# A linear-attention stage with the keys' feature map and the level sum on GpSimd, a compact state, and the next tile's scores moved ahead

## Chip, cores and metric

One core of one Trainium2 chip. The kernel is one program of some 21,700 instructions that computes a whole two-layer model step; the metric is the device time of one execution in microseconds (us), lower is better. The order of the instructions is written out by hand on each engine (TensorE, VectorE, ScalarE, GpSimd, and SyncE for transfers), and engines wait for each other on counted semaphores.

## The reference, cut to what matters

The model has four sublayers on `x` of 2 x 1024 tokens by 128: an attention layer, a mixture of experts, a delta-rule attention and a mixing layer, each behind a layer norm and added to `x`. The change lies in the first. It mixes a local attention with a global linear attention that is summed over five levels: the keys and values themselves and their causal means over blocks of 2, 4, 8 and 16 tokens, each mean multiplied with a small matrix of its level.

```python
def _phi(x):
    return jax.nn.elu(x) + 1.0

def chunked_causal_linear_attention(q, k, v, chunk=128):
    ...
        kv_scan = jnp.cumsum(kv_c, axis=2)
        out = jnp.einsum('bhcd,bhde->bhce', qc, s_kv) + jnp.einsum('bhcd,bhcde->bhce', qc, kv_scan)
        norm = jnp.sum(qc * s_k[:, :, None, :], axis=-1, keepdims=True) + jnp.sum(qc * jnp.cumsum(kc, axis=2), axis=-1, keepdims=True)
        out = out / jnp.maximum(norm, EPS)
...
glob = chunked_causal_linear_attention(q, k, v, chunk=chunk_size)
for lvl in range(num_levels):
    block = 2 ** (lvl + 1)
    k_lvl = causal_block_mean(k, block) @ haar_Wk[lvl].T
    v_lvl = causal_block_mean(v, block) @ haar_Wv[lvl].T
    glob = glob + scale_w[lvl] * chunked_causal_linear_attention(q, k_lvl, v_lvl, chunk=chunk_size)
```

There are 16 heads of 8 dimensions. The feature map is elu(x) + 1, that is max(x, 0) + min(exp(x), 1).

## The kernel before

The stages follow each other: layer norm and projections, local attention, linear attention, the gate and output projection, the experts, the delta rule, the mixing layer. The linear stage works on 16 tiles (`j`) of 128 tokens, in two sequences of eight tiles, each tile in two chunks (`c`) of 64 tokens.

For a tile, TensorE (`linear_pe`) does

- seven preparations of the next tile (`prep_pe`, L436): projections of keys and values of five levels, transposed or not, into PSUM banks 6 and 7;
- the state of each chunk (`state`, L540): feature-mapped keys times values, added up in PSUM banks 4 and 5, one matmul of 144 columns (16 heads of 8 dimensions and a one for the norm) for each level; only the blocks in which the key's head is the value's head are wanted;
- the scores of each level (`scores`, L550), keys against queries, 4 matmuls of 512 columns into banks 0 and 1, one bank for each half of the heads;
- the values of each level and half (`values`, L565, ten in a tile): 16 small matmuls of the masked scores with the values into banks 2 and 3, with, ahead of the first half of each level, the carried-in product of the queries with the state of the chunks before (L576).

Per level, the scores of the next level stand ahead of the values of this one, and preparations are strewn in between. At the end of a tile come the values 8 and 9, then the next tile's first state, then its first scores.

VectorE (`linear_dve`, L618) multiplies the scores with a causal mask out of PSUM (`mask`, L640), ten times a tile, takes the state out of PSUM with the wanted blocks kept (`state`, L630, two instructions), finishes a tile (`finish`: maximum L649, reciprocal L651, reweighting L653, quotient L659), sums the five levels of the tile before (`collect`, L665) and finishes the keys' feature map of the next tile in three pieces (`prep_dve`, L527). ScalarE (`prep_act`, L483) writes exp(keys) (L503) and max(keys, 0) (L504) of these pieces, and the values (L513, L515). GpSimd has nothing to do in this stage; after it, it subtracts the global from the local result in four pieces (L1539), of which each waits for the level sums of its tiles and for all values.

TensorE starts the first tile when the feature map and the values of that tile are there; after the stage it runs 20 filler matmuls (`keep_warm`, L293), waits for the level sums and the first difference, and turns the differences (L1458).

A state that starts a sequence overwrites its PSUM bank, all others add. The buffers: keys and values twice (`KF`, `V9`), masked scores four times (`AT`), states four times (`SB`).

## Time and profile before

| what | value |
|---|---|
| median of 2 runs | 949.35 us (947.49 and 951.22) |
| the profiled execution's own time | 953.65 us |
| its span, first to last instruction | 951.8 us |
| mean granted TensorE clock | 0.837 |
| busy share of the span: TensorE, VectorE, ScalarE, GpSimd | 70%, 68%, 40%, 30% |
| chain that ended last, largest shares | TensorE 56%, VectorE 22%, issue 13% |

Times in the profile are from the start of the span. "PE" is TensorE's matmuls and "PEld" its weight loads, "DVE" VectorE, "ACT" ScalarE, "POOL" GpSimd; "PS" is PSUM, "arena" the large SBUF buffer that most tiles share, "C" the constants. A float32 matmul of the program appears as two instructions. A row of the timeline merges instructions of one line that follow each other: its time is from the first's start to the last's end, and ends of matmuls are modelled, so that the start of the next row is the better measure of what a batch costs. Brackets give the idle time of the engine ahead of the row and who ended it. The granted clock of TensorE has two levels, 1.00 (2.4 GHz) and 0.50 (1.2 GHz).

### The profile page before, as it was taken

What the parts mean: (1) busy time and instruction counts of PE and PEld (TensorE: products, weight loads), DVE (VectorE), ACT (ScalarE), POOL (GpSimd) and SP (SyncE); (2) the same over time, 40 slices, a digit from 0 to 9 for tenths busy, and PEclk for the clock granted to TensorE, in tenths of its full rate; (3) what the DMA queues carried; (4) which work ended last, traced back from release to release, by engine and by line L of the source; (5) the groups of instructions that cost most, each with busy time, mean ns of one, the idle gap of its engine ahead of it and who ended that gap; (6) DMA issues with size and microseconds to landing.
All of it is one profiled execution on the core that took longest, in us unless ns stands there. A gap on an engine that the chain in (4) does not pass through costs nothing.

```text
span 951.8 us, 21693 instructions
## 1 busy us (share of the span) xinstructions
PE 670.2 (70%) x9058; PEld 487.6 (51%) x9058; DVE 643.7 (68%) x1263; ACT 379.8 (40%) x905; POOL 286.6 (30%) x276
## 2 busy tenths in 40 slices
PE   3899999999999999999998789986500000000586
PEld 2688886676666776666766655564400000000474
DVE  6377773466665666655652764346999999899876
ACT  2566665423233332333303311226475454444034
POOL 6555664000000000000002000310387878788310
PEclk9999999999999999999979769998655555555587
DMA  5100000000000000000000004000000000000001
GB/s 182 22 8 11 14 14 13 1 2 2 12 3 2 2 12 3 2 1 2 2 1 2 1 1 90 1 1 1 2 0 0 1 0 0 1 0 0 1 1 44
DMA packets 8065, 10.97 MB, mean 12 GB/s; under 512 B 1296, under 2 KB 5648, under 8 KB 7840
## 3 DMA queue, kind: packets, MB, share of 16 engines
q1 hardware_dynamic: 7968, 9.60, 3.9%
q8 instruction: 71, 1.16, 0.5%
q14 instruction: 26, 0.21, 0.1%
HBM read 6.41 MB, written 1.08 MB: 8 GB/s over the span
## 4 chain that ended last, share of the span: by engine, by line
PE 56%; DVE 22%; issue 13%; POOL 4%; ACT 3%; DMA 1%; DVEq 0%; SPq 0%; POOLq 0%; ACTq 0%
PE PS L584 8%; PE PS L560 7%; PE PS L459 5%; PE PS L355 4%; PE PS L343 3%; PE PS L329 3%; PE PS L576 3%; PE PS L546 3%; PE PS L707 3%; DVE arena L640 2%; PE PS L466 2%; PE PS L720 2%; PE PS L293 2%; DVE arena L1257 2%; DVE arena L1265 1%
## 5 line engine op out<-in xcount | busy, mean ns | idle before, releaser
L640 DVE TENSOR_TENSOR arena<-PS,C 128x512 f32<-128x512 f32 x160 | 105.4, 685 | 100.8 <-PE PS L560 100.7
L924 PE MATMUL PS<-arena 64*64 64x8 f32 x112 | 8.4, 256 | 196.6 <-DVE arena L1309 192.7
L1041 ACT ACTIVATE arena<-arena 128x128 f32<-128x128 f32 x256 | 81.8, 390 | 94.6 <-DVE arena L1265 94.6
L924 PEld LDWEIGHTS PS<-arena 64*64 64x64 f32 x112 | 7.1, 213 | 199.4 <-DVE arena L1277 194.2
L1539 POOL TENSOR_TENSOR arena<-arena 128x512 f32<-128x512 f32 x4 | 4.9, 1269 | 340.8 <-PE PS L584 340.8
L560 PE MATMUL PS<-arena 64*64 64x512 f32 x640 | 89.7, 632 | 7.9 <-DVE arena L640 7.9
L584 PE MATMUL PS<-arena 128*64 128x18 f32 x2560 | 89.0, 212 | 0.0
L1127 POOL TENSOR_TENSOR arena<-arena 128x1024 f32<-128x1024 f32 x32 | 75.2, 2349 | 42.1 <-DVE arena L1265 42.1
L584 PEld LDWEIGHTS PS<-arena 128*64 128x64 f32 x2560 | 85.7, 141 | 0.5
L417 POOL TENSOR_TENSOR arena<-arena 128x512 f32<-128x512 f32 x64 | 66.5, 1039 | 53.1 <-DVE arena L400 50.7
L490 ACT ACTIVATE arena<-PS 128x512 f32<-128x512 f32 (+1 forms) x48 | 23.5, 524 | 137.6 <-PE PS L461 85.5
L391 DVE TENSOR_TENSOR arena<-PS,C 128x512 f32<-128x512 f32 x64 | 43.8, 686 | 23.9 <-PE PS L329 23.9
L576 PEld LDWEIGHTS PS<-arena 128*64 128x64 f32 x640 | 27.1, 138 | 53.5 <-issue 40.5
L1257 DVE TENSOR_REDUCE arena<-arena 128x64 f32<-128x576 f32 x64 | 48.2, 753 | 7.0 <-DVE arena L1253 0.5
L425 ACT ACTIVATE arena<-PS 128x512 f32<-128x512 f32 x64 | 38.2, 597 | 34.7 <-PE PS L343 32.8
L546 PE MATMUL PS<-arena 128*128 128x144 f32 x320 | 49.9, 305 | 1.9 <-ACT arena L515 1.9
L1265 DVE TENSOR_TENSOR arena<-arena,PS 128x512 f32<-128x512 f32 x64 | 44.0, 688 | 5.6
L1259 DVE TENSOR_TENSOR PS<-arena,PS 128x512 f32<-128x512 f32 x64 | 44.5, 696 | 2.2
L1253 DVE TENSOR_TENSOR arena<-arena,PS 128x512 f32<-128x512 f32 x64 | 44.0, 687 | 2.4
L546 PEld LDWEIGHTS PS<-arena 128*128 128x128 f32 x320 | 42.8, 197 | 3.0 <-issue 2.1
L400 DVE TENSOR_REDUCE arena<-arena 128x4 f32<-128x512 f32 x64 | 43.2, 676 | 0.0
L808 POOL TENSOR_TENSOR arena<-arena 128x512 f32<-128x512 f32 x8 | 10.1, 1265 | 109.4 <-ACT arena L858 109.4
(251 smaller groups left out, 1551.1 us busy)
## 6 DMA issues: line engine op xcount, KB each, us to landing
W<-wpack SPq DMA_DIRECT2D x1, 2532.5 KB, 10.7
arena<-arena SPq DMA_DIRECT2D x128, 16.0 KB
arena<-carry_in SPq DMA_DIRECT2D x4, 512.0 KB, 8.4
X<-x SPq DMA_DIRECT2D x4, 256.0 KB, 3.6
out<-X SPq DMA_DIRECT2D x4, 256.0 KB, 2.3
C<-cpack SPq DMA_DIRECT2D x1, 529.0 KB, 6.4
wk<-wkT SPq DMA_DIRECT2D x1, 64.0 KB, 11.0
wv<-wvT SPq DMA_DIRECT2D x1, 64.0 KB, 11.3
```

What stands on the lines that cost most here:

```text
L417: e.tensor_tensor(s, s, rowmax[:, u % 4, :].rearrange("p (h o) -> p h o", o=1).to_broadcast([P, 4, P]), ALU.subtract).then_inc(c_sub, 1)
L459: mm = lambda c, a, b: e.matmul(bank[:, c * P:(c + 1) * P], a, b, start=True, stop=True, skip_group_check=True)
L546: m = e.matmul(bank_of(STATE, l), KF[j % 2][:, 1, l, :], V9[j % 2][:, c, l, :], start=first, stop=True, skip_group_check=True)
L560: m = e.matmul(PS[CH * c:CH * c + CH, hh, :], KF[j % 2][r, 0, l, CH * c:CH * c + CH], qbd[(j // 4) % 2][r, 8 * hh:8 * hh + 8, t0:t0 + CH], ...
L576: e.matmul(bank_of(OUT, l, slice(CH * p, CH * p + CH))[:, c * HE // 2:(c + 1) * HE // 2], qf[:, t0:t0 + CH], SB[:, k % 4, l, :].rearrange( ...
L584: m = e.matmul(bank_of(OUT, l, r).rearrange("p (c a e) -> p c a e", c=2, e=DE)[:, :, hd // 2, :], AT[n % 4][:, h * CH:(h + 1) * CH], V9[j ...
L640: e.tensor_tensor(AT[n % 4].rearrange("p (h t) -> p h t", h=8), PS[:, n % 2, :].rearrange("p (h t) -> p h t", h=8), tri.to_broadcast([P, 8 ...
L1041: e.activation(Ra[:, cols], Rs[(t - 1) % 4][:, cols], ACT.Copy, scale=alp[:, t, h:h + 1]).then_inc(l_Ra, 1)
L1127: e.tensor_tensor(rq.rearrange("p (n c d) -> p n c d", c=2 * DH, d=DH), ring_[:, r0 * RC:(r0 + 2) * RC].rearrange("p (n c d) -> p n c d", ...
L1257: e.tensor_reduce(rx, rkb[par], AX, ALU.add).then_inc(l_x, 1)
L1259: e.tensor_tensor(state(ro), bc(rx.rearrange("p (h c o) -> p h c o", h=LH, o=1), [P, LH, 2 * DH, DH]), keys_at(2, t), ALU.mult).then_inc(l ...
L1265: e.tensor_tensor(Rs[t % 4], Ra, ro, ALU.add).then_inc(l_R, 1)
```

## The change

Five edits of the linear stage:

- the feature map's last step goes from VectorE, where one instruction took the minimum and added, to GpSimd, where it takes two (`prep_phi`);
- the sum over the five levels goes to GpSimd as three additions instead of one reduction (`collect`); the quotient buffer is single, so the quotient of a tile now waits for the level sum of the tile before (`d_glob`);
- the state in PSUM is compact: 20 matmuls in place of 5 for a chunk, each of 32 rows of keys against the 36 columns of the four heads that these rows hold, and one VectorE instruction of 720 elements in place of two of 432 and 288 brings it back to the block form, by a repeated read of PSUM and a mask that holds 1 in the wanted blocks (`gmask`);
- the carried-in product is done for three levels at once ahead of values 0 and for two levels ahead of values 6;
- the first scores of the next tile go ahead of values 9, and its first two masks ahead of the finish of this tile.

```diff
-        def prep_dve(e, j, i):
+        def prep_phi(e, j, i):
 ...
-            e.scalar_tensor_tensor(kf, ephi[:, i, 0:n].rearrange("p (l n) -> p l n", n=P), 1.0, kf,
-                                   ALU.min, ALU.add).then_inc(d_phi, 1)
+            e.tensor_scalar(ephi[:, i, 0:n], ephi[:, i, 0:n], 1.0, None, ALU.min).then_inc(d_min, 1)
+            e.wait_ge(d_min, 3 * j + i + 1)
+            e.tensor_tensor(kf, kf, ephi[:, i, 0:n].rearrange("p (l n) -> p l n", n=P), ALU.add).then_inc(d_phi, 1)
...
             def state(j, c):
...
+                first = j % (NT // NB) == 0 and c == 0
                 for l in range(LV):
-                    first = j % (NT // NB) == 0 and c == 0 and l in (0, 3)
-                    m = e.matmul(bank_of(STATE, l), KF[j % 2][:, 1, l, :], V9[j % 2][:, c, l, :],
-                                 start=first, stop=True, skip_group_check=True)
+                    for g in range(4):
+                        m = e.matmul(PS[32 * g:32 * g + 32, 4, 4 * DE * l:4 * DE * (l + 1)],
+                                     KF[j % 2][:, 1, l, 32 * g:32 * g + 32], V9[j % 2][:, c, l, 4 * DE * g:4 * DE * (g + 1)],
+                                     start=(first and l == 0), stop=True, skip_group_check=True)
...
-                if hh == 0:
+                if s in (0, 6):
+                    bk, a, b = OUT[s // 6]
                     for c in range(2):
                         k = 2 * j + c
-                        e.wait_ge(d_Sb, 2 * k)
+                        e.wait_ge(d_Sb, k)
...
+            scores(0, 0)
             for j in range(NT):
                 state(j, 0)
-                scores(j, 0)
...
                     values(j, 2 * l)
+                    if l + 1 == LV and j + 1 < NT:
+                        e.wait_ge(d_phi, 3 * (j + 2))
+                        e.wait_ge(d_v9, 4 * (j + 2))
+                        scores(j + 1, 0)
                     values(j, 2 * l + 1)
                     if l == 2:
                         state(j, 1)
...
+                e.wait_ge(d_div, 4 * j + 4)
+                if j >= 1:
+                    e.wait_ge(d_glob, j)
...
+            mask(0, 0)
+            mask(0, 1)
+            for j in range(NT):
+                if j > 0:
+                    finish(j - 1)
+                state(j, 0)
+                for s in range(2, 10):
+                    mask(j, s)
+                    if s == 7:
+                        state(j, 1)
+                if j + 1 < NT:
+                    mask(j + 1, 0)
+                    mask(j + 1, 1)
+            finish(NT - 1)
+
+        def linear_pool(e):
+            def collect(j):
                 e.wait_ge(d_quo, 2 * j + 2)
-                e.tensor_reduce(glob[:, j, :], quo.rearrange("p l n -> p n l"), AX, ALU.add).then_inc(d_glob, 1)
+                e.tensor_tensor(quo[:, 0:2, :], quo[:, 0:2, :], quo[:, 2:4, :], ALU.add).then_inc(d_half, 1)
...
+                e.tensor_tensor(quo[:, 0, :], quo[:, 0, :], quo[:, 1, :], ALU.add).then_inc(d_half, 1)
...
+                e.tensor_tensor(glob[:, j, :], quo[:, 0, :], quo[:, 4, :], ALU.add).then_inc(d_glob, 1)
...
             for j in range(NT):
-                state(j, 0)
...
-                finish(j)
+                for i in range(3):
+                    prep_phi(e, j, i)
+                if j >= 2:
+                    collect(j - 2)
+            collect(NT - 2)
             collect(NT - 1)
```

What stands in a row on TensorE at the end of a tile, before: from the second state (L546) over the last preparation (L459), the scores of the last level (L560), the carried-in products (L576) and values (L584) to the next tile's first state, its scores and its first preparation (L461).

```order
L546 MATMUL PS<-arena 128x144 x5
L459 MATMUL PS<-arena,C 128x128 x3
L560 MATMUL PS<-arena 64x512 x4
L576 MATMUL PS<-arena 64x72 x4
L584 MATMUL PS<-arena 64x2x9 x16
L576 MATMUL PS<-arena 64x72 x4
L584 MATMUL PS<-arena 64x2x9 x16
L546 MATMUL PS<-arena 128x144 x5
L560 MATMUL PS<-arena 64x512 x4
L461 MATMUL PS<-wk,hT 128x512
```

And the same place now (L549 is the state, L461 and L463 the preparations, L564 the scores, L581 the carried-in product, L589 the values):

```order
L549 MATMUL PS<-arena 32x36 x20
L461 MATMUL PS<-arena,C 128x128 x3
L564 MATMUL PS<-arena 64x512 x4
L581 MATMUL PS<-arena 64x2x72 x4
L589 MATMUL PS<-arena 64x2x9 x24
L564 MATMUL PS<-arena 64x512 x4
L589 MATMUL PS<-arena 64x2x9 x8
L549 MATMUL PS<-arena 32x36 x20
L463 MATMUL PS<-wk,hT 128x512
```

The scores have moved from behind the next tile's first state to ahead of the last eight values; the state now stands directly ahead of the first preparation.

VectorE at the same boundary, before: the last mask, the finish (L649 to L659), the next tile's state (L630), two masks, the level sum (L665), masks, and between the later masks the feature map (L527).

```order
L640 TENSOR_TENSOR arena<-PS,C 128x512
L649 TENSOR_SCALAR arena<-PS 128x48
L649 TENSOR_SCALAR arena<-PS 128x32
L651 RECIPROCAL arena<-arena 128x80
L653 TENSOR_TENSOR arena<-arena,hsw 128x80
L659 TENSOR_TENSOR arena<-PS,arena 128x384
L659 TENSOR_TENSOR arena<-PS,arena 128x256
L630 TENSOR_TENSOR arena<-PS,C 128x432
L630 TENSOR_TENSOR arena<-PS,C 128x288
L640 TENSOR_TENSOR arena<-PS,C 128x512 x2
L665 TENSOR_REDUCE arena<-arena 128x128
L640 TENSOR_TENSOR arena<-PS,C 128x512 x5
```

And now (L645 mask, L635 state, L654 to L666 finish):

```order
L635 TENSOR_TENSOR arena<-PS,gmask 128x720
L645 TENSOR_TENSOR arena<-PS,C 128x512 x4
L654 TENSOR_SCALAR arena<-PS 128x48
L654 TENSOR_SCALAR arena<-PS 128x32
L656 RECIPROCAL arena<-arena 128x80
L658 TENSOR_TENSOR arena<-arena,hsw 128x80
L666 TENSOR_TENSOR arena<-PS,arena 128x384
L666 TENSOR_TENSOR arena<-PS,arena 128x256
L635 TENSOR_TENSOR arena<-PS,gmask 128x720
L645 TENSOR_TENSOR arena<-PS,C 128x512 x6
```

Of the four masks ahead of the finish, two are the next tile's; the state that follows the finish moved behind them, and feature map and level sum are gone from this engine.

GpSimd at the end of the stage now (before, nothing stood there but the four subtractions, now L1561): the last pieces of the feature map (L529, L531), the level sums of the last three tiles, and the subtractions behind them.

```order
L529 TENSOR_SCALAR arena<-arena 128x512
L531 TENSOR_TENSOR arena<-arena 128x512
L692 TENSOR_TENSOR arena<-arena 128x256
L694 TENSOR_TENSOR arena<-arena 128x128
L696 TENSOR_TENSOR arena<-arena 128x128
L692 TENSOR_TENSOR arena<-arena 128x256
L694 TENSOR_TENSOR arena<-arena 128x128
L696 TENSOR_TENSOR arena<-arena 128x128
L692 TENSOR_TENSOR arena<-arena 128x256
L694 TENSOR_TENSOR arena<-arena 128x128
L696 TENSOR_TENSOR arena<-arena 128x128
L1561 TENSOR_TENSOR arena<-arena 128x512 x4
```

All four subtractions stand behind the level sum of the last tile, where three of them used to run ahead of it.

## Rows read from the trace of the kernel before

**Rows 1.** Busy us (instructions) by engine in two stretches, PEclk, DMA share, GB/s

```profile
196.00:483.00 287.00, 280.27 (x4100) 197.88 (x4098) 181.30 (x337) 90.85 (x238) 0.00 (x0) 1.00 0.02 4
485.20:498.80 13.60, 13.60 (x153) 9.98 (x154) 3.91 (x7) 0.00 (x0) 0.00 (x0) 0.50 0.01 2
```

**Rows 2.** Timeline of one tile, TensorE: start, us, engine, line, operation

```profile
315.49 1.49 PE L546 MATMUL PS<-arena 128*128 128x144 f32 x10
...
316.91 1.09 PE L560 MATMUL PS<-arena 64*64 64x512 f32 x8
...
319.93 1.09 PE L560 MATMUL PS<-arena 64*64 64x512 f32 x8 [0.42 <-DVE arena L640]
...
320.95 0.49 PE L576 MATMUL PS<-arena 128*64 128x72 f32 x8
...
321.26 1.06 PE L584 MATMUL PS<-arena 128*64 128x18 f32 x32
...
330.28 1.49 PE L546 MATMUL PS<-arena 128*128 128x144 f32 x10
...
331.61 0.83 PE L459 MATMUL PS<-arena,C 128*128 128x128 f32 x6
...
336.02 1.49 PE L546 MATMUL PS<-arena 128*128 128x144 f32 x10
```

**Rows 3.** The page's costliest groups: the scores' row (busy, mean ns, idle before)

```profile
L560 PE MATMUL PS<-arena 64*64 64x512 f32 x640 | 89.7, 632 | 7.9 <-DVE arena L640 7.9
```

**Rows 4.** Timeline of the same tile, VectorE

```profile
315.61 0.30 DVE L649 TENSOR_SCALAR arena<-PS 128x48 f32<-128x48 f32 x2 [0.75 <-PE PS L584]
...
317.72 0.96 DVE L630 TENSOR_TENSOR arena<-PS,C 128x432 f32<-128x432 f32 x2
...
318.60 1.27 DVE L640 TENSOR_TENSOR arena<-PS,C 128x512 f32<-128x512 f32 x2
...
321.05 1.29 DVE L640 TENSOR_TENSOR arena<-PS,C 128x512 f32<-128x512 f32 x2
```

**Rows 5.** VectorE's groups by form, the state's two instructions

```profile
L630 DVE TENSOR_TENSOR arena<-PS,C 128x432 f32<-128x432 f32 x30 | 18.0, 602 | 10.4 <-PE PS L546 10.4
L630 DVE TENSOR_TENSOR arena<-PS,C 128x288 f32<-128x288 f32 x30 | 13.4, 446 | 0.0
```

**Rows 6.** Timelines of other stages, TensorE: alternating array halves; loads of 32 columns

```profile
566.31 1.09 PE L727 MATMUL PS<-C,arena 128*64 128x128 f32 x16
...
646.56 4.01 PEld L904 LDWEIGHTS PS<-W,hT 128*32 128x32 f32 x128 [0.76 <-issue]
```

**Rows 7.** GpSimd's groups by form, operations of other stages

```profile
L1150 POOL TENSOR_TENSOR arena<-arena 128x128 f32<-128x128 f32 x32 | 13.4, 419 | 0.1
...
L1523 POOL TENSOR_SCALAR arena<-arena 128x512 f32<-128x512 f32 x4 | 5.8, 1485 | 0.2 <-ACT arena L1563 0.2
```

**Rows 8.** Timeline of the first tile's start, and of ScalarE within a later tile

```profile
166.88 1.03 DVE L527 SCALAR_TENSOR_TENSOR arena<-arena 128x512 f32<-128x512 f32 x2 [9.43 <-ACT arena L504]
...
170.70 2.35 PE L546 MATMUL PS<-arena 128*128 128x144 f32 x10 [1.91 <-ACT arena L515]
...
329.43 0.49 ACT L504 ACTIVATE arena<-PS 128x384 f32<-128x384 f32 x1
```

**Rows 9.** Timeline of the last tile and the end of the stage

```profile
484.13 1.09 PE L560 MATMUL PS<-arena 64*64 64x512 f32 x8 [1.93 <-DVE arena L640]
...
502.42 4.94 POOL L1539 TENSOR_TENSOR arena<-arena 128x512 f32<-128x512 f32 x4 [340.83 <-PE PS L584]
...
503.33 0.45 DVE L653 TENSOR_TENSOR arena<-arena,hsw 128x80 f32<-128x80 f32 x1
504.74 1.26 DVE L665 TENSOR_REDUCE arena<-arena 128x128 f32<-128x640 f32 x1
...
506.06 2.08 PE L1458 MATMUL PS<-C,arena 64*64 64x64 f32 x64 [1.51 <-DVE arena L665]
```

**Rows 10.** One line's instructions: duration ns min/median/max, first and last start

```profile
L653 DVE TENSOR_TENSOR arena<-arena,hsw x16: 241/241/448, 193.5 to 503.3; 128x80 f32<-128x80 f32 x16
```

More of the change, by code:

```diff
@@ L125, in program @@
         hsw = sb("hsw", [P, 4 * LV])
+        gmask = sb("gmask", [P, NH * DE])
         pos[0] = 0
@@ L213, in program @@
             sem("c_" + n) for n in ("S", "add", "max", "sub", "P", "T", "PT", "O", "rec", "loc"))
-        d_u, d_kvw, d_e, d_phi, d_v9 = (sem("d_" + n) for n in ("u", "kvw", "e", "phi", "v9"))
-        d_st, d_Sb, d_S, d_A, d_av, d_den, d_rden, d_rw, d_quo, d_glob = (
-            sem("d_" + n) for n in ("st", "Sb", "S", "A", "av", "den", "rden", "rw", "quo", "glob"))
+        d_u, d_kvw, d_e, d_phi, d_v9, d_mask = (sem("d_" + n) for n in ("u", "kvw", "e", "phi", "v9", "mask"))
+        d_half, d_min = sem("d_half"), sem("d_min")
+        d_st, d_Sb, d_S, d_A, d_av, d_div, d_quo, d_glob = (
+            sem("d_" + n) for n in ("st", "Sb", "S", "A", "av", "div", "quo", "glob"))
         e_diff, e_dT, e_dTs, e_g, e_gh, e_al, e_alpha, e_mix, e_mT, e_mTs, e_out = (
@@ L624, in state @@
                     e.wait_ge(d_av, 5 * (k - 3) + 5)
-                for bk, a, b in STATE:
-                    o = SB[:, (k + 1) % 4, a:b, :]
-                    if c == 1 and (j + 1) % (NT // NB) == 0:
-                        e.memset(o, 0.0).then_inc(d_Sb, 1)
-                    else:
-                        e.tensor_tensor(o.rearrange("p l (h e) -> p l h e", e=DE),
-                                        PS[:, bk, 0:(b - a) * HE].rearrange("p (l h e) -> p l h e", l=b - a, e=DE),
-                                        smask.rearrange("p (l h) o -> p l h o", l=1).to_broadcast([P, b - a, NH, DE]),
-                                        ALU.mult).then_inc(d_Sb, 1)
+                o = SB[:, (k + 1) % 4, :, :]
+                if c == 1 and (j + 1) % (NT // NB) == 0:
+                    e.memset(o, 0.0).then_inc(d_Sb, 1)
+                else:
+                    e.tensor_tensor(o.rearrange("p l (g n) -> p l g n", g=4),
+                                    PS[:, 4, 0:LV * 4 * DE].rearrange("p (l g n) -> p l g n", l=LV, g=1).to_broadcast([P, LV, 4, 4 * DE]),
+                                    gmask.rearrange("p (l g n) -> p l g n", l=1, g=4).to_broadcast([P, LV, 4, 4 * DE]),
+                                    ALU.mult).then_inc(d_Sb, 1)
             def mask(j, s):
@@ L661, in finish @@
                                     .to_broadcast([P, (b - a) * NH, DH]), ALU.mult).then_inc(d_quo, 1)
+            e.wait_ge(zeroed, 4)
+            e.wait_ge(v9_ones, 2)
+            e.tensor_copy(gmask.rearrange("p (h e) -> p h e", e=DE), smask.to_broadcast([P, NH, DE])).then_inc(d_mask, 1)
+            e.wait_ge(d_mask, 1)
+            mask(0, 0)
[13 more added lines that the diff above has]
+        def linear_pool(e):
             def collect(j):
                 e.wait_ge(d_quo, 2 * j + 2)
[L665 to L667 removed]
+                e.tensor_tensor(quo[:, 0:2, :], quo[:, 0:2, :], quo[:, 2:4, :], ALU.add).then_inc(d_half, 1)
+                e.wait_ge(d_half, 2 * j + 1)
+                e.tensor_tensor(quo[:, 0, :], quo[:, 0, :], quo[:, 1, :], ALU.add).then_inc(d_half, 1)
+                e.wait_ge(d_half, 2 * j + 2)
+                e.tensor_tensor(glob[:, j, :], quo[:, 0, :], quo[:, 4, :], ALU.add).then_inc(d_glob, 1)
             e.wait_ge(v9_ones, 2)
[L669 to L670 removed]
             for j in range(NT):
[L672 to L683 removed]
+                for i in range(3):
[3 more added lines that the diff above has]
+            collect(NT - 2)
             collect(NT - 1)
@@ L1535, in _ @@
                  .then_inc(v9_ones, 1)
+            linear_pool(e)
             for q in range(NQ):
```

34 lines of the change are left out of this document (8 added, 26 removed).

## The prediction

> **What bounds the kernel now.** I read the busy shares first, then the stretches, then one tile instruction by instruction. The change touches one stage, the linear attention from 166 to 506 us. There TensorE is the bound: from 196 to 483 us it is busy 280.27 of 287.00 us at a granted clock of 1.00 [rows 1]. One tile takes 20.53 us, from its first state at 315.49 to the next tile's at 336.02 [rows 2]. The reader should look for two things in that tile. TensorE waits for nothing but VectorE, once, 0.42 us ahead of the second scores at 319.93, and the page's row on the scores puts all of their idle time down to the masks: 7.9 us, which is 14 such waits (5.9) and a longer one in the last tile, below [rows 2, 3]. And VectorE, which has slack over the tile, is late only at the boundary, where the finish (315.61 to 317.72) and the state (317.72, 0.96) stand ahead of the next tile's first masks at 318.60 [rows 4]. So work taken off VectorE is worth nothing by itself; what counts is TensorE's issue time, this one wait, and what happens at the two ends of the stage, where other engines set the time.
>
> **The change part by part.** Per tile:
>
> *Early scores.* The next tile's first scores now go ahead of the last values, and VectorE does that tile's two first masks ahead of the finish. The wait of 0.42 goes. What is late next is the carried-in product at the head of values 0: it needs both states of its tile, and the state product now stands behind masks and finish. From the start of the early scores VectorE needs 1.12 until the masks start (319.93 to 321.05), 1.29 for two masks, 2.11 for the finish, about 0.91 for the state and 0.06 for the handover (the masks end at 319.87, TensorE starts at 319.93): 5.49 [rows 2, 4]. The state of 720 elements is an estimate along the line through 432 (602 ns) and 288 (446 ns) elements [rows 5]; it cannot be under the mask's 0.69 for 512, and I bound it above by 1.8, double the estimate, as a PSUM source repeated four times stands in no row. TensorE meanwhile has scores 1.02 (319.93 to 320.95), values 9 at 0.53 (half of 1.06), a state 1.25 (below), two preparations 1.58 (316.91 to 319.93 less 1.02 and the wait) and scores 1.02: 5.40 [rows 2]. A new wait of 0.09 remains. Net -0.33, at 14 boundaries.
>
> *Compact state.* Two states cost TensorE 1.42 (315.49 to 316.91) and 1.33 (330.28 to 331.61) [rows 2]. Five matmuls of 144 columns become 20 of 36, each on 32 columns of the array. The nearest row is the one with the same tile shape: 128 loads in 4.01 us, 31 ns each, with 96 columns [rows 6]. Each matmul is two instructions in the trace (ten for five), so 40 x 31 ns = 1.25. Saved 0.25 per tile. If each took the 39 ns of the eight carried-in instructions (320.95 to 321.26) it would be 1.55, a loss of 0.35 per tile; the other end is the array's own time, 180 columns on each of four parts at 2.0 ns (below), 0.36, but no row shows a spacing under 31 ns. I take 1.25.
>
> *Merged carried-in product.* Five batches of 0.31 (320.95 to 321.26) = 1.55 become one of 4 x 216 and one of 4 x 144 columns. Eight matmuls of 128 columns on alternating array halves took 1.09 against 0.49 for four of 72: 0.60 for 736 columns, 0.82 ns per column [rows 2, 6]. So 0.31 + 576 x 0.82 ns = 0.78 and 0.31 + 288 x 0.82 ns = 0.55, together 1.33: -0.22. If the halves did not overlap, a column would cost 2.0 ns (512 columns in one array quarter in 1.02, [rows 2]) and the two batches 2.88: +1.33.
>
> State and carried-in product together: -0.47 in 16 tiles, -7.5; with 14 x -0.33 = -4.6 the steady part is -12.1.
>
> *GpSimd's share.* The minimum costs 1.485 for 512 elements, the addition 1.24 (4.94 / 4), so 2.72, and half of it, 1.36, for the middle piece: 6.8 per tile; the level sum, over 256, 128 and 128 elements, 0.62 (half of 1.24) + 0.42 + 0.42 = 1.46 [rows 7, 9]. GpSimd idles in this stage (busy 0.00 in 287 us, [rows 1]), so 8.3 of some 20 us fits. Queued behind each waiting minimum are the other pieces and then the level sum of an older tile; the early scores wait for the third piece, and the next finish for the sum. ScalarE delivers the third piece at 329.92 [rows 8]; GpSimd is done by about 332.7. The early scores would start near 335.5 (336.02 less values 9), so 2.8 us of cover; if that is gone, each microsecond goes into every tile. The sum ends 1.5 later, before the finish needs it. In the steady part I cost both at nothing.
>
> *The first tile has no cover.* VectorE's first feature map begins at 166.88 and TensorE starts at 170.70, released by ScalarE's values [rows 8]. On GpSimd the three pieces take 2.72 + 1.36 + 2.72, with five handovers of 0.05: ready at 173.9. **+3.3.**
>
> *The end.* Until now GpSimd's four subtractions began at 502.42 and only the last waited for VectorE's reduction (504.74, 1.26); TensorE turned at 506.06 [rows 9]. Now the three adds stand ahead of all four: the quotient is ready at 504.5 to 504.7, the sum at 506.1, the first difference at 507.3, the second at 508.6, against a second turn at 507.1. **+1.5**, as the turns then queue on TensorE.
>
> *The last tile.* Without preparations TensorE has 3.82 against VectorE's 5.49, so the wait of 1.93 becomes 1.67: -0.3 [rows 9].
>
> *Clock.* After that wait the granted clock was 0.50 from 485.2 to 498.8, 13.6 us [rows 1]; at 1.00 this stretch would be up to 6.8 shorter. I leave it as it is in the forecast, since the wait stays nearly as long. At the end TensorE's idle time grows from 1.51 (it began at 504.55, [rows 9]) to about 2.8, longer than the one ahead of that fall; I charge **+2.0**, half of four microseconds' work, between 0 and the last tile's 6.8.
>
> *GpSimd beside VectorE.* VectorE's reweighting, both of whose inputs are in SBUF, took 241 ns in the median of 16 and 448 at most; the slow one is the one at 503.33, while GpSimd's subtractions ran [rows 9, 10]. The Trainium skill (GPSIMD Engine Reference, 1. Specifications) says that GpSimd shares its SBUF interfaces with VectorE, with contention for VectorE instructions that have two SBUF inputs; the trace agrees in this one case, and by that rule moving work to GpSimd also costs VectorE time (rival 5). By the times above GpSimd is between two tiles when the finish runs, so the sum holds nothing for it.
>
> **The sum.** -12.1 + 3.3 + 1.5 - 0.3 + 2.0 = -5.6, against the profiled execution's own 953.65 us (span 951.8), so 948.0 there. That execution lies 4.3 above the median of 949.35 of the two runs shown; the terms are differences, so I take them off the median: 944.
>
> **The rivals.**
> 1. *The last tile keeps its clock.* For it: its wait is shorter, and TensorE turned at 506.06 after an idle 1.51 as usual. Against: 1.93 sufficed for the fall, and the tile has less work on TensorE than others. Then -6.8 more: 937.
> 2. *The boundary chain becomes the bound.* The state product costs 1.8 instead of 0.91, or the finish gains a wait for GpSimd; the wait at values 0 is then 1.0 per tile, 14 x 0.9 = 12.6 more: 957. For it: TensorE and VectorE are 0.09 apart by my sum. Against: the rows on the same product scale by size [rows 5].
> 3. *Slower: the merged carried-in matmuls do not overlap.* Place: the first and seventh values of each tile. Price 2.88 against 1.33, 1.55 x 16 = 25, less the vanished wait of 1.3: 968. It decides from 1.68 per tile upward, where the forecast's 5.6 is used up. For it: long matmuls on one half could hold the queue. Against: the eight alternating matmuls of [rows 6] cost about 1 ns per column, half the price of one quarter alone.
> 4. *GpSimd is late*, so that the early scores wait for the feature map: it would take 2.8 us more than my rows give before anything shows; 14 us per microsecond beyond. At 1 us beyond: 958.
> 5. *GpSimd runs beside every finish.* The reweighting then takes 448 ns instead of 241, 16 x 0.21 = 3.3 on the boundary chain: 947. Against: by [rows 8] GpSimd's work for a tile ends before the early scores, and its next piece comes after the third preparation.
>
> **How the numbers follow.** Forecast 944: chance 0.45; rival 1 0.25; rival 2 0.14; rival 3 0.07; rival 4 0.03; rival 5 0.03; something else 0.03. The range runs from 931 (rival 1 with an unpriced gain of 6) to 958 (rival 2 with its bound); beyond it lie rival 3 and part of 4. About 2%, 19 us, is what a measurement of this kernel can tell from no change. Faster by more needs rival 1 and every other term at its better end: 0.07. Slower by more needs rival 3 or a late GpSimd: 0.04. Within: 0.89.
>
> **What would show it.** Right: the tile period falls from 20.53 to near 19.75; the scores' wait for masks at each boundary is gone and a wait of about 0.1 stands at the carried-in product, released by the state; state batches near 1.25, carried-in batches near 0.78 and 0.55; TensorE starts the first tile near 174; the first turn after the stage comes about 5 us after the last values instead of 3.9. Wrong: a period above 20.3 with VectorE's state as the releaser (rival 2), a first batch above 1.5 (rival 3), scores released by GpSimd (rival 4), or a granted clock below 1.00 between 200 and 480 us, which no step here allows for.

## The result, and the profile after

The changed kernel takes 925.63 us in the median of 11 runs (919.58 to 927.11), the kernel before 951.46 in 10 runs beside it: a ratio of 0.973, 95% interval 0.9701 to 0.9759. The forecast was 944, its range 931 to 958. The profiled execution took 927.31 us (span 925.4), 26.4 us of span less than the one of before.

Stretches of the changed kernel: TensorE is still the bound of the stage, busy 260.16 of 262 us at a granted clock of 1.00 (columns: the stretch, its length, busy us of TensorE, its loads, VectorE, ScalarE and GpSimd, clock, DMA share, GB/s). GpSimd now works 119 us in it. The second row is the last tile with the one before it; the clock stays at 1.00 there, where before it fell to 0.50 [rows 1]. It falls later, behind the stage (last row).

```profile
178.00:440.00 262.00, 260.16 (x4580) 171.86 (x4580) 138.65 (x247) 90.95 (x238) 118.98 (x123) 1.00 0.02 4
440.00:472.40 32.40, 30.42 (x617) 19.93 (x617) 19.29 (x36) 6.49 (x17) 10.24 (x12) 1.00 0.01 3
...
479.60:483.40 3.80, 3.80 (x32) 2.24 (x28) 0.00 (x0) 2.08 (x3) 2.47 (x5) 0.60 0.02 4
```

One tile on TensorE, the answer to [rows 2]: the state is L549, the scores L564, the carried-in product L581, the values L589.

```profile
309.21 1.12 PE L463 MATMUL PS<-wk,hT 128*128 128x512 f32 x2
...
321.43 0.57 PE L549 MATMUL PS<-arena 128*32 128x36 f32 x40
321.93 0.94 PE L461 MATMUL PS<-arena,C 128*128 128x128 f32 x6
322.79 1.09 PE L564 MATMUL PS<-arena 64*64 64x512 f32 x8
323.81 0.76 PE L581 MATMUL PS<-arena 128*64 128x144 f32 x8
324.40 1.53 PE L589 MATMUL PS<-arena 128*64 128x18 f32 x48
325.86 1.09 PE L564 MATMUL PS<-arena 64*64 64x512 f32 x8
...
327.45 0.57 PE L549 MATMUL PS<-arena 128*32 128x36 f32 x40
327.95 1.12 PE L463 MATMUL PS<-wk,hT 128*128 128x512 f32 x2
...
330.47 1.38 PE L581 MATMUL PS<-arena 128*64 128x216 f32 x8
```

The reader should see three things. A tile takes 18.74 us (309.21 to 327.95) instead of 20.53. A state takes 0.50 us (321.43 to 321.93, 327.45 to 327.95) instead of 1.42 and 1.33. And the carried-in product for three levels takes 1.21 (330.47 to the next values at 331.68) although the row shows no wait: the wait sits inside the batch, as VectorE at the same boundary shows, the answer to [rows 4]:

```profile
326.98 1.29 DVE L645 TENSOR_TENSOR arena<-PS,C 128x512 f32<-128x512 f32 x2 [1.78 <-PE PS L564]
...
329.47 0.89 DVE L666 TENSOR_TENSOR arena<-PS,arena 128x384 f32<-128x384 f32 x2
330.28 0.90 DVE L635 TENSOR_TENSOR arena<-PS,gmask 128x720 f32<-128x720 f32 x1
331.09 1.28 DVE L645 TENSOR_TENSOR arena<-PS,C 128x512 f32<-128x512 f32 x2
```

Masks, finish (its last part is L666) and state product follow each other without a gap, and the product is done only at about 331.1, in the middle of that batch. In the last tile the same batch is split visibly, below: its first half waits for the finish (which frees the banks), its second half for the product.

First tile, last tile and end on TensorE, the answers to [rows 8, 9]:

```profile
175.30 1.98 PE L564 MATMUL PS<-arena 64*64 64x512 f32 x8 [5.58 <-POOL arena L531]
...
177.97 1.53 PE L463 MATMUL PS<-wk,hT 128*128 128x512 f32 x2
...
440.40 1.13 PE L463 MATMUL PS<-wk,hT 128*128 128x512 f32 x2
...
461.60 0.62 PE L581 MATMUL PS<-arena 128*64 128x216 f32 x4 [1.00 <-DVE arena L666]
462.42 0.62 PE L581 MATMUL PS<-arena 128*64 128x216 f32 x4 [0.20 <-DVE arena L635]
...
472.43 2.36 PE L295 MATMUL PS<-nmaskb,identb 128*128 128x256 bf16 x20
477.96 3.04 PE L1479 MATMUL PS<-C,arena 64*64 64x64 f32 x64 [3.18 <-POOL arena L1561]
```

The same marks in the kernel before, the first preparation inside the first tile, the one 14 tiles later, and the fillers behind the last values:

```profile
174.74 1.13 PE L461 MATMUL PS<-wk,hT 128*128 128x512 f32 x2
...
461.61 1.12 PE L461 MATMUL PS<-wk,hT 128*128 128x512 f32 x2
...
502.19 2.36 PE L293 MATMUL PS<-nmaskb,identb 128*128 128x256 bf16 x20
```

By these marks the 26.4 us of span divide so: 0.9 lost ahead of the stage; 2.3 lost from there to the first preparation (177.97 against 174.74 is 3.2 in all); 24.4 gained over 14 tiles (262.43 us between the preparations at 177.97 and 440.40, against 286.87 before), 1.75 each; 8.5 gained from there to the end of the values (32.0 us to 472.43 against 40.6 to 502.19); 1.7 lost up to the first turn and 1.7 behind it.

### The profile page after: what moved, and what is told of

It reads as the page before. It is cut to its first block, busy times and chain, and to the rows that moved or that the text cites. A ratio compares the mean times of both kernels' runs of the same rounds, so it can differ in the third digit from the quotient of the medians.

```text
span 925.4 us, 22911 instructions
## 1 busy us (share of the span) xinstructions
PE 642.7 (69%) x9634; PEld 454.9 (49%) x9634; DVE 597.0 (65%) x1168; ACT 380.4 (41%) x905; POOL 424.0 (46%) x420
## 3 DMA queue, kind: packets, MB, share of 16 engines
q8 instruction: 76, 1.25, 0.6%
## 4 chain that ended last, share of the span: by engine, by line
PE 55%; DVE 22%; issue 13%; POOL 6%; ACT 3%; DMA 1%; SPq 0%; DVEq 0%; POOLq 0%; ACTq 0%
PE PS L589 8%; PE PS L564 7%; PE PS L461 5%; PE PS L357 4%; PE PS L345 4%; PE PS L331 4%; PE PS L728 3%; PE PS L581 2%; PE PS L468 2%; PE PS L741 2%; PE PS L295 2%; DVE arena L1278 2%; DVE arena L1286 2%; PE PS L742 1%; POOL arena L1165 1%
## 5 line engine op out<-in xcount | busy, mean ns | idle before, releaser
L645 DVE TENSOR_TENSOR arena<-PS,C 128x512 f32<-128x512 f32 x160 | 102.8, 684 | 143.8 <-PE PS L564 143.8
L529 POOL TENSOR_SCALAR arena<-arena 128x512 f32<-128x512 f32 (+1 forms) x48 | 61.1, 1272 | 153.9 <-ACT arena L506 153.9
L589 PEld LDWEIGHTS PS<-arena 128*64 128x64 f32 x2560 | 83.7, 138 | 40.0 <-issue 38.1
L564 PE MATMUL PS<-arena 64*64 64x512 f32 x640 | 88.0, 620 | 6.2 <-POOL arena L531 5.6
L419 POOL TENSOR_TENSOR arena<-arena 128x512 f32<-128x512 f32 x64 | 66.5, 1039 | 53.1 <-DVE arena L402 52.2
L589 PE MATMUL PS<-arena 128*64 128x18 f32 x2560 | 87.2, 211 | 0.0
L829 POOL TENSOR_TENSOR arena<-arena 128x512 f32<-128x512 f32 x8 | 10.1, 1267 | 109.0 <-ACT arena L879 109.0
L393 DVE TENSOR_TENSOR arena<-PS,C 128x512 f32<-128x512 f32 x64 | 43.7, 685 | 23.9 <-PE PS L331 23.9
L531 POOL TENSOR_TENSOR arena<-arena 128x512 f32<-128x512 f32 (+1 forms) x48 | 52.3, 1090 | 4.0
L357 PE MATMUL PS<-arena 128*64 128x9 f32 x1024 | 42.2, 207 | 0.1
L431 ACT ACTIVATE arena<-arena 128x512 f32<-128x512 f32 x64 | 40.1, 626 | 5.1 <-POOL arena L419 5.0
```

What stands on the lines that cost most here:

```text
L357: m = e.matmul(PS[CH * (h % 2):CH * (h % 2) + CH, 6 + j % 2, o:o + DE], probT[u % 2][:, hh * P + CH * c:hh * P + CH * c + CH], v9l[:, 2 * ...
L419: e.tensor_tensor(s, s, rowmax[:, u % 4, :].rearrange("p (h o) -> p h o", o=1).to_broadcast([P, 4, P]), ALU.subtract).then_inc(c_sub, 1)
L529: e.tensor_scalar(ephi[:, i, 0:n], ephi[:, i, 0:n], 1.0, None, ALU.min).then_inc(d_min, 1)
L531: e.tensor_tensor(kf, kf, ephi[:, i, 0:n].rearrange("p (l n) -> p l n", n=P), ALU.add).then_inc(d_phi, 1)
L564: m = e.matmul(PS[CH * c:CH * c + CH, hh, :], KF[j % 2][r, 0, l, CH * c:CH * c + CH], qbd[(j // 4) % 2][r, 8 * hh:8 * hh + 8, t0:t0 + CH], ...
L589: m = e.matmul(bank_of(OUT, l, r).rearrange("p (c a e) -> p c a e", c=2, e=DE)[:, :, hd // 2, :], AT[n % 4][:, h * CH:(h + 1) * CH], V9[j ...
```

## The experiments

The theory after the result, called S: the state is the missed gain, since its small matmuls follow each other at 12.5 ns an instruction (0.50 us for 40; each matmul is two instructions) and not at the 31 ns that the forecast took from the delta rule's loads [rows 6]. Rival R1: the gain lies in the order. Rival R2: in the clock. All ratios are to the kernel before, run beside each.

**The state alone.** The kernel before with the compact state and nothing else.

```diff
...
                 for l in range(LV):
...
-                    m = e.matmul(bank_of(STATE, l), KF[j % 2][:, 1, l, :], V9[j % 2][:, c, l, :], ...)
+                    for g in range(4):
+                        m = e.matmul(PS[32 * g:32 * g + 32, 4, 4 * DE * l:4 * DE * (l + 1)], ...)
...
```

VectorE's one product of 720 elements and its mask come with it, as in the changed kernel.

> The kernel before with one edit, the compact state (20 matmuls of 36 columns per chunk, one VectorE product). Theory S (the missed gain is the state: it costs TensorE 0.50 us, not 1.25): the state batches stand at 0.50 in the profile, two of them save 1.75 per tile; at the boundary TensorE gets to the second scores 0.85 earlier while VectorE's chain is unchanged, so the wait of 0.42 there grows to about 1.2 and takes half of the gain back: a tile of about 19.65, 16 x 0.9 = 13 to 14 us, 936 to 940. Rival R1 (the gain comes from the order, the early scores, and the short batches in the changed kernel only look short because they overlap their neighbours there): -3 us or less, about 948. Rival R2 (the gain is TensorE's clock): the tile stays near 20.5 and only stretches at 0.50 change.

935.55 us, ratio 0.9869 (0.9793 to 0.9946). On TensorE at the boundary:

```profile
310.17 0.57 PE L548 MATMUL PS<-arena 128*32 128x36 f32 x40
310.67 1.09 PE L563 MATMUL PS<-arena 64*64 64x512 f32 x8
...
314.55 1.09 PE L563 MATMUL PS<-arena 64*64 64x512 f32 x8 [1.29 <-DVE arena L642]
...
329.91 0.57 PE L548 MATMUL PS<-arena 128*32 128x36 f32 x40
```

The state takes 0.50 here too, in the old order, and a tile 19.74 (310.17 to 329.91), where S asked for 19.65. The wait for masks has grown from 0.42 to 1.29: half of the gain is given back because VectorE is late. S holds; R1's 948 lies above all four runs (932.52 to 943.39). R2 falls, as the tile got shorter by 0.79 while the granted clock was 1.00 over these tiles in both kernels.

**The dense state in the changed kernel.**

```diff
...
-                    for g in range(4):
-                        m = e.matmul(PS[32 * g:32 * g + 32, 4, 4 * DE * l:4 * DE * (l + 1)], ...)
+                    m = e.matmul(bank_of(STATE, l), KF[j % 2][:, 1, l, :], V9[j % 2][:, c, l, :], ...)
...
```

VectorE's two products of 432 and 288 elements come back with it.

> The changed kernel with the dense state put back (5 matmuls of 144 columns into two banks, two VectorE products). Theory S: two states cost 2.75 again, VectorE's chain gets 0.15 longer, but the wait at the carried-in product (0.36 of each tile) is covered by the longer states: a tile of 20.1, some 20 us more than the changed kernel, 945 to 953, so close to the kernel before. Rival R1 (order): 926 to 932, the order alone keeps the gain. Rival R2 (clock): the tile stays at 18.7.

942.78 us, ratio 0.9945 (0.9913 to 0.9977); a little under the 945 to 953 that S asked for, and far from R1's 926 to 932.

```profile
306.85 1.49 PE L549 MATMUL PS<-arena 128*128 128x144 f32 x10
308.18 0.83 PE L461 MATMUL PS<-arena,C 128*128 128x128 f32 x6
...
317.34 1.02 PE L580 MATMUL PS<-arena 128*64 128x216 f32 x8
318.19 1.06 PE L588 MATMUL PS<-arena 128*64 128x18 f32 x32
...
326.68 1.49 PE L549 MATMUL PS<-arena 128*128 128x144 f32 x10
```

A tile takes 19.83 (306.85 to 326.68) with states of 1.33. Order, merged product and GpSimd's share together are worth 0.70 of the 1.79, and without a wait the merged batch costs 0.85 (317.34 to 318.19). From here to the changed kernel the two states save 1.66, but the preparation behind each takes 0.10 more (308.18 to 308.94 here, 321.93 to 322.79 there), 0.20 in all, and a wait of 0.36 appears: 1.09 net.

**The state in halves**, 64 rows by 72 columns.

```diff
...
-                    for g in range(4):
-                        m = e.matmul(PS[32 * g:32 * g + 32, 4, 4 * DE * l:4 * DE * (l + 1)], ...)
+                    for g in range(2):
+                        m = e.matmul(PS[64 * g:64 * g + 64, 4, 8 * DE * l:8 * DE * (l + 1)], ...)
...
```

> The changed kernel with the state in halves: 10 matmuls of 64 rows of keys against 72 columns for a chunk in place of 20 of 32 against 36, the same wanted blocks, VectorE reads each PSUM element twice instead of four times. It asks what sets the 12.5 ns from one instruction to the next. If columns of the data (36 or 72 through one part of the array, all parts at once): 20 instructions at 25 ns, 0.50 us for a state, the time unchanged. If the weights loaded (32 or 64 columns at once): also 25 ns. If each instruction has a fixed price of 12.5 ns: 0.25 us for a state, 0.5 per tile less on TensorE, of which the wait at the carried-in product takes back what VectorE's chain allows: 0 to -4 us. If halves do not run side by side: 0.50 x 2 = 1.0 for a state, +1.0 per tile less the wait of 0.36, some +10 us.

926.98 us, ratio 0.9766 (0.969 to 0.9842), a tile of 18.91. A state takes 0.75 (327.83 to 328.58), 37.5 ns an instruction: none of the four figures. The first was wrongly worked out: each half of the array has to take 10 x 72 / 2 = 360 columns where a quarter takes 20 x 36 / 4 = 180, so data alone ask for about twice the time, not the same. The next run has the price of a column. The tile grew by 0.17 only, not by the 0.50 of two states: the values ahead of each state came out 0.10 shorter (308.43 to 308.91 here, 308.13 to 308.71 there), and the batch of the carried-in product, part of which is a wait, took 1.05 instead of 1.21.

**The spacing by itself.** The changed kernel, profiled once, with 32 matmuls in each of eight forms behind the stage. A column group is the 32 columns of the array that the weights of such a matmul occupy. For example A:

```diff
+            for i in range(32):
+                g = i % 4
+                e.matmul(PS[32 * g:32 * g + 32, 0, 0:36], wk_[:, 32 * g:32 * g + 32], hb[:, 0:36], ...)
+            keep_warm(e, 0, 20)
```

> The changed kernel with eight batches of 32 matmuls added behind the stage, between groups of fillers, results read by nobody. Read is the spacing from one instruction to the next (64 instructions in a batch). A: weights of 32 contiguous columns, 36 columns of data, rotating over four column groups. B: the same with 96 columns of data. C: weights of 32 columns at stride 64, 36 columns. D: stride 64, 96 columns. E: 64-column weights, two halves, 18 columns. F: the same, 72 columns. G: as A, but always in one group. H: 128-column weights, 144 columns. If the data set the spacing: A 12.5 ns, B about 32, C 12.5, D 32, E about 12, F 25, G 50 (one group does the work of four), H near 145. If the stride of the weights made the 31 ns of the delta rule's rows: A and B 12.5 to 15, C and D 31. If a weight load sets a floor by its columns: A 12.5, E 25 to 31 whatever the data.

The batches A, C, E and G, each with the start of the fillers that follow (the granted clock was 1.00 throughout):

```profile
477.06 0.77 PE L1672 MATMUL PS<-W 128*32 128x36 f32 x64
477.77 2.36 PE L295 MATMUL PS<-nmaskb,identb 128*128 128x256 bf16 x20
...
483.80 2.02 PE L1680 MATMUL PS<-W,hT 128*32 128x36 f32 x64
485.75 2.36 PE L295 MATMUL PS<-nmaskb,identb 128*128 128x256 bf16 x20
...
492.20 2.05 PE L1688 MATMUL PS<-W 128*64 128x18 f32 x64
494.18 2.36 PE L295 MATMUL PS<-nmaskb,identb 128*128 128x256 bf16 x20
...
500.91 2.27 PE L1695 MATMUL PS<-W 128*32 128x36 f32 x64
503.11 2.36 PE L295 MATMUL PS<-nmaskb,identb 128*128 128x256 bf16 x20
```

From start to start, divided by 64: A (32 packed columns, 36 of data) 11.1 ns, B (96 of data) 22.8, C (weights at stride 64, 36 of data) 30.5, D (stride 64, 96 of data) 29.2, E (64 columns of weights, 18 of data) 30.9, F (64 and 72) 33.6, G (as A in one column group) 34.4, H (128 and 144) 122.5. A column of data through one group costs 34.4 / 36 = 0.95 ns an instruction, and four groups in turn divide that by 3.1 with 36 columns and by 4 with 96 (if one group would take 96 x 0.95 ns, an estimate from G). What made the delta rule's rows cost 31 ns is the stride of the weights: from A to C the stride changes, with the buffer that the weights lie in (W, then hT), and the size of the data does nothing in C and D. And 64 packed columns of weights cost 31 ns with only 18 columns of data (E). E has two groups where A has four, so the runs do not separate the number of columns from the number of groups.

The Trainium skill (TensorE: Matmul & The Clock Gate, The mechanism) says that a weight load overlaps with matmuls in flight "only when row_grp differs", that is, where the two use different groups of rows. The batches A and G use all rows, and only the column group changes: 11.1 against 34.4 ns, loads included; the measurement decides. The same page (Back-to-back issue gap) gives some 25 ns from start to start as a floor for small matmuls; by it a state would cost 40 x 25 ns = 1.0 us, an estimate from the page, and the trace has 0.50.

**Late scores.** The changed kernel with the scores behind the state and the masks behind the finish again.

```diff
-            scores(0, 0)
             for j in range(NT):
                 state(j, 0)
+                scores(j, 0)
...
-                    if l + 1 == LV and j + 1 < NT:
-                        scores(j + 1, 0)
```

> The changed kernel with the next tile's first scores back behind its first state, and its first two masks back behind the finish. Theory (early scores are worth more once the state is short): with a state of 0.50 TensorE comes to the second scores early, as in the kernel before with the compact state alone, where it waits 1.29 for the masks; the wait of 0.36 at the carried-in product goes in return: a tile of about 18.74 - 0.36 + 1.29 = 19.67, 14 x 0.93 = 13 us, 936 to 941. Rival (early scores are worth the 0.33 per tile of the prediction, as the wait they remove was 0.42): +5 us, 930 to 932. Rival (they are worth nothing beside the compact state): 924 to 928.

934.98 us, ratio 0.9822 (0.975 to 0.9894): 9 us over the changed kernel, a tile of 19.62.

```profile
317.34 1.09 PE L564 MATMUL PS<-arena 64*64 64x512 f32 x8 [1.28 <-DVE arena L644]
```

The wait of 1.28 is there as expected, in every steady tile. The median lies between the theory's 936 to 941 and the rival's 930 to 932; the tile, near the 19.67 expected, decides for the theory, though its 13 us came out as 9. The profiled execution took 937.83, 10.5 more than that of the changed kernel: 12.3 come from 14 tiles at 0.88, less what the two differ in elsewhere (here the granted clock stayed at 1.00 up to 510 us, where the changed kernel's fell to 0.60 behind the stage).

**Feature map and level sum on VectorE.**

```diff
+                    if s == 3 and j > 0:
+                        collect(j - 1)
+                    if s in (6, 7, 8) and j + 1 < NT:
+                        prep_dve(e, j + 1, s - 6)
...
-            linear_pool(e)
```

> The changed kernel with the feature map and the level sum back on VectorE (the feature map behind the seventh to ninth mask, the level sum behind the fourth, one instruction each as in the kernel before); GpSimd again idles until the four subtractions. Theory (GpSimd's share brings the steady part nothing, because VectorE has slack away from the boundary, and costs at both ends): the tile stays at 18.7, the first tile starts 3.3 us earlier, the first turn behind the stage comes 1.5 earlier and the clock there falls less: 918 to 922. Rival (the work taken off VectorE is part of the gain): a tile of 19 or more, masks late, 928 to 935.

922.65 us, ratio 0.9691 (0.9628 to 0.9754). First scores at 170.74 behind a first projection at 161.76, the turn with an idle time of 1.50:

```profile
170.74 1.99 PE L563 MATMUL PS<-arena 64*64 64x512 f32 x8 [2.02 <-ACT arena L517]
...
474.76 2.08 PE L1470 MATMUL PS<-C,arena 64*64 64x64 f32 x64 [1.50 <-DVE arena L673]
```

Both ends are repaired; tiles of 18.82 and 18.95 (preparations at 287.94, 306.76 and 325.71) show that GpSimd's share was worth 0.1 to 0.2 per tile, not nothing. In the median the offload costs about 3 us, but the intervals of the two ratios overlap, so this loss is not shown.

**Fillers in the last tile of the kernel before.**

```diff
+                    if j + 1 == NT and l == 0:
+                        keep_warm(e, 6, 16)
                     if l + 1 < LV:
                         scores(j, l + 1)
```

> The kernel before with 16 filler matmuls, whose results nobody reads, in the last tile ahead of its second scores, where TensorE waited 1.93 us. Clock theory (the idle time of the last tile makes the granted clock fall for some 13 us, which costs up to 6.8): no 0.50 in that stretch in the profile, 943 to 946 where the kernel before takes 950 to 951. Rival (the clock falls there for another reason, or on and off in any run): 949 to 952, 0.50 still to be seen in the last tile.

945.92 us in ten runs, ratio 0.9951 (0.992 to 0.9982): 16 useless matmuls make the kernel 5 us faster, near the theory and outside the rival's range.

```profile
480.00:490.00 10.00, 9.79 (x138) 5.87 (x137) 7.75 (x15) 0.00 (x0) 0.00 (x0) 1.00 0.01 2
490.00:500.00 10.00, 8.73 (x162) 7.12 (x158) 6.67 (x13) 0.00 (x0) 3.41 (x3) 1.00 0.01 3
```

The granted clock is 1.00 where the kernel before had 0.50 from 485.2 to 498.8 [rows 1]. The second half of the rival, on and off, holds in part: of the 13 executions of the kernel before beside this run three took 945.2 to 945.5 us at a mean granted clock of 0.848 or 0.849, and seven 951.2 to 956.0 at 0.835 to 0.841, while all ten with fillers lie from 943.2 to 948.6. So the clock does not fall alike in every execution of the kernel before; where it fell in those that left no trace is not known.

**The state product off the boundary chain.** Built on the kernel with feature map and level sum on VectorE.

```diff
                     if l + 1 == LV and j + 1 < NT:
+                        state(j + 1, 0)
                         scores(j + 1, 0)
...
+                    state(j + 1, 0)
                     mask(j + 1, 0)
                     mask(j + 1, 1)
```

> The kernel of the run with feature map and level sum on VectorE, and in it the next tile's first state ahead of its first scores, both ahead of the last values, so that VectorE's state product runs beside the scores and not behind the finish. Theory (the wait of 0.36 per tile at the carried-in product is the tail of the chain masks, finish, state product): the product leaves the chain, the wait goes, a tile of 18.4, 14 x 0.36 = 5 us less than the kernel it is built on: 913 to 917. Rival (the product delays the masks instead, 0.90 us ahead of them, or TensorE then waits for the feature map): no change, 918 to 922, with a wait released by the masks or the feature map.

920.29 us, ratio 0.9665 (0.9603 to 0.9726), a tile of 18.83: the theory falls, though not by its rival.

```profile
327.82 1.02 PE L580 MATMUL PS<-arena 128*64 128x216 f32 x8 [0.38 <-DVE arena L664]
```

The wait is as long, now ended by the finish: the product left VectorE's chain, and the state's 0.50 left TensorE's work beside it.

**The changed kernel again, the mixed kernel, and a preparation ahead of the carried-in product.** The mixed kernel leaves all but the first feature map and the last level sum on GpSimd and has the early state of the run before; the third adds to it:

```diff
-                    for i in range(2 * l, min(2 * l + 2, 7)):
+                    for i in ((0, 1), (3,), (4, 5), (6,), ())[l]:
...
+                    if l == 0 and j + 1 < NT:
+                        prep_pe(e, j + 1, 2)
                     values(j, 2 * l)
```

> The changed kernel again, beside the two that follow: 923 to 928, a tile of 18.74.

> The changed kernel with three edits: the feature map of the first tile alone and the level sum of the last tile alone on VectorE, the rest stays on GpSimd; the next tile's first state ahead of its first scores, as in the run before. If GpSimd's share is harmless between the two ends: a tile of 18.8 with the wait of 0.38 at the carried-in product released by the finish, first scores 3.5 us earlier and first turn 1.5 earlier than in the changed kernel, 918 to 921. If it matters in the steady part that VectorE has 2.6 us less per tile: a tile of 18.6 or less, 915 to 917.

> The kernel of the run named mixed with one preparation of 0.96 us moved from behind the first values of a tile to ahead of their carried-in product. Theory (the last wait of a tile is VectorE's finish, which must free the output banks; TensorE's sum without it is 18.45): the preparation covers the wait of 0.38, a tile of 18.45, 15 x 0.38 = 5.7 us less than the mixed kernel, 913 to 916. Rival (the preparation waits for ScalarE's copy itself, or the later ones do): 918 to 921.

926.39 us (0.9752, 0.9706 to 0.9797), 921.12 (0.97, 0.9659 to 0.9742) and 917.81 (0.9667, 0.9626 to 0.9709). The mixed kernel keeps the wait of 0.38, released by the finish, and its tile of 18.83 is that of the run before: with the early state GpSimd's share is worth nothing in the steady part. With the preparation ahead the wait is gone there, and a tile takes 18.54. The median is 3.3 us under the mixed one, where 5.7 were expected, and outside the 913 to 916 of the theory (the preparation takes 1.06 in the new place, 305.72 to 306.78, and 0.96 in the old):

```profile
303.20 1.12 PE L463 MATMUL PS<-wk,hT 128*128 128x512 f32 x2
...
305.72 1.12 PE L468 MATMUL PS<-wv,hT 128*128 128x512 f32 x2
306.78 1.02 PE L589 MATMUL PS<-arena 128*64 128x216 f32 x8
...
321.74 1.13 PE L463 MATMUL PS<-wk,hT 128*128 128x512 f32 x2
```

**The values in quarters.** The last kernel, with what the spacing run says of 64 columns of weights put to use.

```diff
-                    r = slice(CH * (hd % 2), CH * (hd % 2) + CH)
-                    m = e.matmul(..., AT[n % 4][:, h * CH:(h + 1) * CH], V9[j % 2][:, :, l, hd * DE:(hd + 1) * DE], ...)
+                    for g in range(2):
+                        r = slice(CH * (hd % 2) + 32 * g, CH * (hd % 2) + 32 * g + 32)
+                        m = e.matmul(..., AT[n % 4][:, h * CH + 32 * g:h * CH + 32 * g + 32], ...)
```

> The kernel of the run with the early preparation, and in it every matmul of the values cut in two, 16 of 32 rows of scores in place of 8 of 64 for a half level. The spacing run gave 31 ns per instruction for weights of 64 columns whatever the data, and 11 for packed weights of 32 columns over four column groups. Theory (that load sets the price of the values too, 31 ns x 16 = 0.50 us for a half level): 32 instructions at 11 to 12.5 ns are 0.36 to 0.40, ten half levels a tile save 1.0 to 1.4, of which 0.1 may come back as a wait for the finish: a tile of 17.1 to 17.6 in place of 18.54, 899 to 906. Rival (something else of the values sets their 31 ns, the two short pieces of data of 9 elements or the adding in PSUM; twice the instructions then cost twice the time): a tile of 23.5, about 1000.

896.61 us in six runs (894.83 to 900.21), ratio 0.9436 (0.9401 to 0.9472): the fastest here, 29 us under the changed kernel, and a little under the 899 to 906 of the theory.

```profile
315.81 0.74 PE L598 MATMUL PS<-arena 128*32 128x18 f32 x64
316.48 0.33 PE L470 MATMUL PS<-C,arena 128*128 128x128 f32 x1
```

Twice the instructions, at 10.5 ns instead of 31 (0.67 / 64, 315.81 to 316.48). Preparations at 294.03, 311.30 and 329.26 make tiles of 17.27 and 17.96. In this kernel TensorE also has a few idle times of up to 1.2 us that nothing in the trace ends; what they are was not tried.

## Why the prediction was wrong

*What bounds the kernel.* Right: TensorE's issue time is the bound, before and after.

*Compact state.* This step failed: "128 loads in 4.01 us, 31 ns each, with 96 columns [rows 6] ... I take 1.25". The two instruction streams have the same tile shape and different weights: the delta rule's lie at a stride of 64 elements, the state's are packed, and A against C gives 11.1 and 30.5 ns for the two. Measured 0.50, two states 1.75 per tile less instead of 0.25. The far end, 0.36, was worked out and then set aside because no row showed it; the measured value lies near it, and the range did not go down to that end ((1.25 - 0.36) x 32 = 28 us).

*Early scores.* The mechanism was right, and the term grew: the wait at the second scores is gone, a wait at the carried-in product took its place, 0.36 per tile instead of 0.09, since TensorE's cover of 5.40 lost 0.75 to the short state. Its make-up was half right: only the second half of the batch needs the state product, the first needs the finish. With the compact state the early scores are worth 0.88 per tile (late scores), not 0.33.

*Merged carried-in product.* Mis-sized a little: 0.85 without the wait and 0.59 (323.81 to 324.40) are 1.44, not 1.33. Rival 3 did not come.

*State product on VectorE.* Estimated 0.91 for 720 elements, measured 0.90, in the view by form that answers to [rows 5]:

```profile
L635 DVE TENSOR_TENSOR arena<-PS,gmask 128x720 f32<-128x720 f32 x30 | 27.0, 902 | 3.6 <-PE PS L549 3.6
```

The reweighting, one line's durations as in [rows 10]:

```profile
L658 DVE TENSOR_TENSOR arena<-arena,hsw x16: 241/241/243, 198.0 to 473.6; 128x80 f32<-128x80 f32 x16
```

*GpSimd.* Its pieces took 1485 and 1270 ns for 512 elements, against 1485 and 1240 taken from [rows 7, 9]; the 256 elements of the middle piece took 846 and 728, more than half of that. The feature map was done at 324.31 (its last addition started at 323.04), 1.55 ahead of the scores at 325.86, where 2.8 of cover were predicted. Rival 5 did not come: the reweighting took 241 to 243 ns in all tiles (the row above). Its mechanism shows where GpSimd does run beside it: the reweighting took 448 ns at the most in the run with the feature map on VectorE, where the subtractions again ran beside the last finish, as in [rows 10]. What the Trainium skill (GPSIMD Engine Reference, 1. Specifications) says of the shared interface fits these rows.

*First tile and end.* Predicted +3.3 and +1.5. TensorE starts the first tile 4.6 later (175.30 against 170.70), of which 0.9 arose ahead of the stage, so 3.7; the short state gives 1.4 of it back by the first preparation. From the last values to the first turn it takes 5.5 instead of 3.9, 1.7 more.

*Clock.* Behind the stage it fell as predicted (0.60 in 3.8 us), and 1.7 were lost against the 2.0 charged; as that was a choice between 0 and 6.8, the close size is luck. In the last tile the step "I leave it as it is" failed: the clock stayed at 1.00, rival 1. Of the 8.5 gained there 3.5 are one tile (1.79) and the two states of the last one (1.75); that the other 5.0 are the clock is argued and not shown: they fit the 13.6 us at half clock of before, and the fillers gave 5 us there. What decides the fall is open: with a wait of 2.78 us in the last tile the profile of late scores kept 1.00, that of the state alone shows 0.83 from 470 to 480.

So of the 20.8 us between -5.6 and -26.4, about 13 are the steady tiles (14 x 0.95: the state's 1.50 with the larger wait, the longer preparations and the merged product set against it), 7 the last tile, and the rest cancels.

## What to carry to other kernels

A spacing may be taken from another row only when the weights lie the same way there: packed or strided, and how many columns. Weights of 32 packed columns that rotate over four column groups follow each other at 10 to 13 ns here with 18 or 36 columns of data, 64 columns in two groups or a stride of 64 at 31; so cut small matmuls into quarters rather than halves. When a term's two ends are 28 us apart over the program, the range has to reach both. And when TensorE's time falls, work out anew which VectorE chain is late at the boundary, and put independent TensorE work ahead of that wait.

## What the runs showed that was not expected

A stride of 64 in the weights costs as much as 64 packed columns in place of 32: 30.5 and 30.9 ns, against 11.1. Cutting the values in two halved no data, doubled the instructions and made them a third cheaper (0.67 against 1.0 us for 64 and 32). Sixteen filler matmuls shortened the kernel before by 5 us in the median. A preparation behind a compact state takes 0.10 us longer than one behind a dense one.
